# Two slots of a recurrence begun one phase later, and its statistics merged in two goes

## The edit

Slot 14 moves from stream 5 to stream 6, which now holds slots 14 and 15. Stream 6 takes no turns in the third phase, and nine turns alone in a new last phase. Slot 12 is added by GpSimd rather than VectorE. The first 112 chunks of the statistics are aggregated in the last turn of the first part, and their count, mean and sum of squares are written as one record in front of the last 16 chunks; the final aggregation takes that stretch alone. The filling matmuls are 16 rather than 28.

```diff
-STREAMS = [(0, 2), (2, 2), (4, 3), (7, 3), (10, 3), (13, 2), (15, 1)]
-PHASES = [(((0, 1), (0, 1, 2)), 38), (((2, 3), (2, 3, 4)), 19), (((3, 4), (3, 4, 5, 6)), 19), (((4, 5, 6),), 10),
-          (((5, 6),), 20)]
+STREAMS = [(0, 2), (2, 2), (4, 3), (7, 3), (10, 3), (13, 1), (14, 2)]
+PHASES = [(((0, 1), (0, 1, 2)), 38), (((2, 3), (2, 3, 4)), 19), (((3, 4), (3, 4, 5)), 19), (((4, 5, 6),), 10),
+          (((5, 6),), 19), (((6,),), 9)]
 EARLY_T = 3
-DVE_SLOTS = 12
-HOLD_CLOCK = 28
+DVE_SLOTS = 13
+MOST = 112
+HOLD_CLOCK = 16
...
                         dve.bn_stats(wx_st[:, g - WX_LAG, :], to).then_inc(wxs_done, 1)
+                        if last and k == WX_LAG:
+                            dve.wait_ge(wxs_done, MOST)
+                            dve.bn_aggr(wx_most, wx_st.rearrange("p a b -> p (a b)")[:, 0:MOST * 6]).then_inc(most_done, 1)
+                        if last and k == WX_LAG + 1:
+                            dve.wait_ge(most_done, 1)
+                            merged = wx_st.rearrange("p a b -> p (a b)")[:, MOST * 6 - 3:MOST * 6]
+                            dve.memset(merged[:, 0:1], float(MOST * CN))
+                            dve.tensor_copy(merged[:, 1:2], wx_most[:, 0:1])
+                            dve.tensor_scalar(merged[:, 2:3], wx_most[:, 1:2], float(MOST * CN), None, ALU.mult).then_inc(most_done, 1)
...
             dve.wait_ge(wxs_done, CHUNKS)
-
-
-            dve.bn_aggr(wx_s[:, 0:2], wx_st.rearrange("p a b -> p (a b)")).then_inc(f_dve, 1)
+            dve.wait_ge(most_done, 2)
+
+            dve.bn_aggr(wx_s[:, 0:2], wx_st.rearrange("p a b -> p (a b)")[:, MOST * 6 - 3:CHUNKS * 6]).then_inc(f_dve, 1)
```

More of the change, by code:

```diff
@@ L184, in build_program @@
         wx_s = cut_e(11)
+        wx_most = cut_e(2)
         table = cut_e(1)
@@ L221, in build_program @@
         s_wc_ps, s_mats = sem("wc_psum"), sem("mats_split")
+        most_done = sem("most_stats_merged")
         f_dve, f_pe, f_act, w_ready = sem("fold_dve"), sem("fold_pe"), sem("fold_act"), sem("scan_weights")
```

## What the kernel has to compute

```python
Wx = jnp.einsum('bti,hi->bth', x, W)          # x: here the layer norm of t
flat = Wx.reshape(B * T, H)
mean = jnp.mean(flat, axis=0)
var = jnp.var(flat, axis=0)
Wx = ((flat - mean) * jax.lax.rsqrt(var + BN_EPS) * gamma + beta).reshape(B, T, H)
def step(yt, wx_t):
    yt = jax.nn.sigmoid(wx_t + yt @ Vt)
    return (yt, yt)
```

## Where the time went without the edit

| | |
|---|---|
| median of 3 runs | 1277.43 us (1276.97 to 1279.02) |
| profiled execution, its own time | 1276.24 us |
| its span in the trace | 1274.3 us |
| busy: PE, DVE, ACT, POOL | 1174.8, 1049.7, 704.2, 629.5 us |
| PE matmuls of L513, 4608 of them | 891.9 us busy |
| DMA moved over the span | 156.03 MB |

### Its profile

One profiled execution on the slowest core, in us unless ns is written; L12 is line 12 of the kernel. 1 busy time (PEld: TensorE's weight loads), 2 busy tenths in 40 slices (PEclk: granted clock), 3 DMA queues, 4 the chain that ended last, 5 costly groups with the idle time before them and its releaser, 6 DMA issues.

```text
span 1274.3 us, 20136 instructions
## 1 busy us (share of the span) xinstructions
PE 1174.8 (92%) x6157; PEld 1116.2 (88%) x6157; DVE 1049.7 (82%) x1370; ACT 704.2 (55%) x1441; POOL 629.5 (49%) x560
## 2 busy tenths in 40 slices
PE   5999999999999999999999999999999988973950
PEld 5999999999999999999999999999999976632640
DVE  5688888888888888888888888888888798963988
ACT  3555555555555555555555555565555526752630
POOL 3555545454545554555454545454555520396490
PEclk9999999999999999999999999999999989996985
DMA  8344444444444444445444555554534259199298
GB/s 142 51 76 74 79 77 77 77 76 76 76 76 76 76 76 76 76 76 99 103 100 101 102 101 102 101 104 99 108 73 102 51 165 389 47 363 409 80 361 327
DMA packets 363183, 156.03 MB, mean 122 GB/s; under 512 B 351712, under 2 KB 352640, under 8 KB 361088
## 3 DMA queue, kind: packets, MB, share of 16 engines
q1 hardware_dynamic: 362016, 154.96, 50.6%
q10 hardware_dynamic: 1120, 0.50, 0.2%
HBM read 78.35 MB, written 77.07 MB: 122 GB/s over the span
## 4 chain that ended last, share of the span: by engine, by line
PE 86%; DVE 5%; POOL 4%; ACT 2%; DMA 2%; issue 1%; SPq 0%; DVEq 0%; ACTq 0%
PE bank L513 66%; PE bank L599 7%; PE bank L536 2%; PE bank L547 2%; PE bank L553 2%; PE bank L546 2%; PE bank L537 2%; PE bank L551 2%; PE bank L552 2%; DVE wxB L983 2%; POOL wxB L795 1%; POOL wxA L795 1%; DMA wxB<-wx_scratch 1%; POOL extra L795 1%; DMA work<-x 1%
## 5 line engine op out<-in xcount | busy, mean ns | idle before, releaser
L513 PE MATMUL bank<-operands 128*128 128x392 f32 (+2 forms) x4608 | 891.9, 347 | 1.5 <-POOL operands L741 1.5
L513 PEld LDWEIGHTS bank<-operands 128*128 128x128 f32 x4608 | 842.7, 188 | 8.8 <-issue 2.0
L936 DVE RECIPROCAL extra<-extra 128x392 f32<-128x392 f32 x128 | 332.2, 2596 | 109.8 <-ACT extra L691 109.1
L756 POOL TENSOR_TENSOR operands<-extra,operands 128x392 fp32r<-128x392 f32 x128 | 139.0, 1086 | 304.0 <-ACT operands L674 304.0
L663 ACT ACTIVATE work<-bank,extra 64x56 f32<-64x56 f32 (+2 forms) x192 | 110.7, 577 | 163.5 <-PE bank L513 163.1
L756 POOL TENSOR_TENSOR operands<-work,operands 128x392 fp32r<-128x392 f32 x128 | 132.6, 1036 | 113.8 <-DVE operands L910 113.8
L674 ACT ACTIVATE extra<-bank 128x392 f32<-128x392 f32 x128 | 63.8, 498 | 206.4 <-PE bank L547 206.4
L748 POOL TENSOR_TENSOR operands<-work,operands 128x392 fp32r<-128x392 f32 (+1 forms) x128 | 126.6, 989 | 91.4 <-ACT operands L663 89.8
L926 DVE BATCH_NORM_STATS2 extra<-work 128x392 f32 (+1 forms) x128 | 117.2, 916 | 14.1 <-DVE work L919 11.1
L741 POOL TENSOR_TENSOR operands<-work,operands 128x392 fp32r<-128x392 f32 x128 | 120.8, 966 | 12.3 <-ACT operands L647 12.3
L905 DVE SCALAR_TENSOR_TENSOR work<-extra,work 128x392 f32<-128x392 f32 x128 | 106.6, 833 | 13.3 <-DVE extra L898 10.6
(11 more groups left out here) (99 smaller groups left out, 1155.9 us busy)
## 6 DMA issues: line engine op xcount, KB each, us to landing
work<-x SPq DMA_DIRECT2D x64, 392.0 KB, 6.2
t_scratch<-work SPq DMA_DIRECT2D x256, 98.0 KB, 2.4
wx_scratch<-work SPq DMA_DIRECT2D x64, 392.0 KB, 5.8
wxB<-wx_scratch SPq DMA_DIRECT2D x9, 1568.0 KB, 12.9
wxA<-wx_scratch SPq DMA_DIRECT2D x7, 1568.0 KB, 9.1
wxB<-t_scratch SPq DMA_DIRECT2D x14, 784.0 KB, 8.6
wxA<-t_scratch SPq DMA_DIRECT2D x14, 784.0 KB, 9.4
out<-wxB SPq DMA_DIRECT2D x14, 784.0 KB, 7.7
```

The lines of the kernel that those rows point to most:

```text
L513: mm = pe.matmul(o[:, a - first:b - first, :], wk[:, n_conv, half, blk, dx, :], src[:, rows, dx:dx + W], start=(n == 0), stop=(n == last))
L756: pool.tensor_tensor(lo[:, n, :], whole[:, n, :], f32(hi[:, n, :]), ALU.subtract).then_inc(signal, 1)
L936: dve.reciprocal(rs_t[:, k % 2, :], sd_t[:, k % 2, :]).then_inc(rs_done, 1)
```

## Expected

The prediction took GpSimd's adds, then VectorE's remaining adds, to set the end. GpSimd's end -20, VectorE's tail -6 and the handover -1.5 us took 1277.4 to 1250 us, range 1244 to 1259.

## Measured

The edit saved 2.5% of the run time.

The changed kernel takes 1246.62 us (median of 4, 1246.26 to 1246.86); the kernel before took 1278.22 us beside it. The ratio is 0.9753 (95% interval 0.9736 to 0.977): 31.6 us faster.

A forecast was written before the change was run, and what follows sets the result against it.

The forecast's parts named there:

- the handover: Start of the recurrence: twelve fewer filling matmuls of 0.19 us give 1 to 2 us, provided the shortened aggregation is ready.
- GpSimd's end: GpSimd's last work: about 28 us of wait saved, 8.5 us paid for slot 12, so 20 us earlier, about 1222.
- VectorE's tail: VectorE's adds left after GpSimd stops: two half-slots fewer, 6 us less.
- the stall: Recurrence waiting for slots 14 and 15, VectorE idle 18.28 and 10.76 us: phase 3's remaining 18 rounds run in it.
- the nine added rounds of the last stream: Stream 6's longer chain: 38 rounds take about 43 us, steps end near 1211, before GpSimd's end.
- the feared fall of TensorE's clock: Fewer fillers lower the clock at the handover, single-stream rounds slow, stream 6 ends last: 1280 us; chance of slower 0.04.

## Afterwards

### Why the prediction was right, and where a term was too small

The main cause is the order of the streams. With slots 14 and 15 begun one phase later and the third phase run during their transfers, and nothing else of the change but slot 12's move to GpSimd, the kernel took 1250.55 us against 1276.94 (ratio 0.9785, 0.977 to 0.98): 26.4 us of the whole gain of 31.6. The sum of the prediction was 27.5 us, and the two traces differ by 29.9: the handover gave 1.4 us more than its term, the closing part 1.0 and the first part 0.3 that were not in the sum, GpSimd's end 0.2 more, and VectorE's tail 0.5 less.

- That the stall was to be filled was right. VectorE had waited 18.28 and 10.76 us for the two transfers; 3.85 us are left. The turns of stream 3 (slots 7 to 9) end at 1159.8, where the prediction said 1165. By the order of turns, the first of the two sigmoids in this row is its last:

```profile
1159.35 1.03 ACT L719 ACTIVATE wxB<-bank 128x336 f32<-128x336 f32 x2 [0.18 <-PE bank L602]
```

  Of the 5 us, 3.2 are the earlier start of the whole recurrence. The rest changed nothing, as GpSimd was adding the stream before it until 1164.
- That GpSimd's end moves by 20 us was right: from its first to its last work 137.3 us became 117.1. GpSimd's wait of 28.73 us for stream 3 is gone, and slot 12, which it now adds, costs 25.40 / 3 = 8.5 us.
- That VectorE's tail behind GpSimd loses 6 us was right: 5.5. VectorE adds a slot in two halves, and slot 12 is no longer its to add: two halves fewer explain it. The prediction read 2.49 us for one from a chain of waits; by the instructions' own length one takes 2.80 us, two 5.6. But the move of slot 12 is not a gain by itself. With slot 12 given back to VectorE in the changed kernel the ratio was 0.976 (0.9745 to 0.9775) against 0.9753.
- That the nine added rounds of the last stream stay inside GpSimd's time was right: the steps end at 1211.2, GpSimd at 1218.8. That they end at 1211, as reckoned, is luck. The 38 turns of stream 6 took 47.4 us (1163.82 to 1211.17) where the prediction reckoned 43, and the shorter handover let them begin 2.9 us earlier than the 1166.74 that it counted from. A part of the excess is the feared fall of TensorE's clock, which did come in the rounds of the single stream: from about 1203.3 on the two matmul records of a step take 1.13 us instead of 0.66 and a round 1.56 instead of 1.09. In the rounds just before, TensorE had run 0.66 of each 1.09 us. The stretches in question:

```profile
core 0: us, PE busy (x) PEld busy (x) DVE busy (x) ACT busy (x) POOL busy (x), PEclk, DMA share, GB/s
1200.00:1205.00 5.00, 3.21 (x9) 1.66 (x10) 2.53 (x5) 1.53 (x5) 5.00 (x3) 0.86 0.92 347
1205.00:1210.00 5.00, 3.66 (x8) 1.51 (x7) 1.56 (x4) 1.07 (x3) 5.00 (x2) 0.50 1.00 346
```

  A granted clock of 0.50 is the lower level, 1.2 of 2.4 GHz. It cost about 2.0 us (four rounds of 0.47 and one of 0.16) on a stream that ended 7.6 us before GpSimd. The rest of the excess is not divided here; the granted clock was also low, 0.55, from 1165 to 1170, behind TensorE's wait of 2.92 us for the transfers.
- The handover was mis-sized, and put down to the wrong part. The prediction gave 1 to 2 us to twelve filling matmuls fewer, each taken as 0.19 us. A filler took 0.245 us there (6.88 / 28), but before the change the fillers were through 0.92 us before TensorE could go on; what ended the wait was the aggregation over 768 elements, 3.62 us. It now takes 99 elements and 0.60 us, and the handover is 2.9 us shorter. The fewer fillers are a condition of that: with 28 of them put back the matmul behind the aggregation started 2.0 us late and the kernel took 1250.23 us. How long they take goes with the clock: 16 took 3.66 us in the changed kernel's trace (granted 0.84 from 1045 to 1050) and 5.02 us in the one with slot 12 given back to VectorE (0.50). The fear that fewer fillers let the clock fall and so cost time here is not borne out: from 1040 to 1056 the mean granted clock was 0.71, against 0.79 before, and yet 2.9 of the aggregation's 3.0 us were gained by GpSimd's first work. What the shorter handover brings at the end without the new order stays open in size: with the statistics and fillers alone the kernel took 1275.46 us against 1276.94, ratio 0.9985 (0.9972 to 0.9999).
- Another 1.0 us, from VectorE's last add to the end, was not in the sum. The sync engine's last wait, for the stores of slot 15, was 6.2 us before and is 5.1 us now. With the order of the streams and slot 12's move alone it is 5.1 us too, so it comes with them and not with the statistics; with slot 12 given back to VectorE it is 6.7.

### What to carry to other kernels

Where several engines run one list of turns in the same order, a turn whose data is late stops all of them, and every engine that feeds on their results; put work that is ready into the wait and begin the late stream after it, even if that leaves some rounds to a single stream. Reckon the gain at the engine that ends last (GpSimd here), not at the stall, and look for the next limit close behind it: after this change the DMA engines have almost no free time (a share of 0.92 or more from 1141 to about 1237 us), and freeing GpSimd further, by giving slot 12 back to VectorE, brought nothing that the times show (1246.45 against 1246.62 us). A filler is worth only as many as end before the wait that it fills; shorten the wait, and the fillers must be cut with it.

### What the runs showed of the hardware

In these traces GpSimd's and VectorE's instructions with two operands from SBUF hold each other up, whole instructions long. The minimum, median and maximum of VectorE's half-slot adds from SBUF in the kernel before, in ns, then with the new order and slot 12 given back to VectorE, where GpSimd's adds were over:

```profile
L983 DVE TENSOR_TENSOR wxB<-wxB x6: 2796/2799/14698, 1230.2 to 1255.7; 128x1568 f32<-128x1568 f32 x6
```

```profile
L995 DVE TENSOR_TENSOR wxB<-wxB x6: 2789/2794/2816, 1211.0 to 1224.6; 128x1568 f32<-128x1568 f32 x6
```

The first add lasts 14.70 us beside GpSimd and 2.79 us without it. In the second of these kernels it was GpSimd that waited: two comparisons of 112 columns took 19.91 us, one of them 19.48, while VectorE went through its adds, where three of them take 1.33 us otherwise. VectorE's steps of the recurrence, which read one operand from SBUF and write PSUM, ran beside GpSimd's adds at 0.63 us for 336 columns (1132.40 in the kernel before) and took the same while GpSimd was idle (1170.92), so they were not held up. The Trainium skill's page "SBUF — State Buffer" ("Who interferes with whom") says that a VectorE instruction with two SBUF inputs contends with a GpSimd instruction that reads SBUF. In its "Summary: rules for kernel authors" the Trainium skill's page "SBUF — State Buffer" says that the second of the two to issue fully blocks until the first finishes. The traces agree on which instructions exclude each other, but the wait could last over several instructions of the other engine. In the kernel before GpSimd's four adds of 4.24 us each ended at about 1228, 1232, 1237 and 1241 and its comparisons at 1242.2, and VectorE's first add, begun at 1230.2, was through at 1244.9. In one trace the two engines took turns instead: with the old order of streams and the new statistics, GpSimd's four adds took 22.14 us rather than 16.96, and the longest of VectorE's adds 6.88. So the measurement decides: behind a run of such instructions, be ready to wait for the whole run.
